# Causal attention: another order of the key tiles within each half of the queries

## The diff under test

The key tiles of each half are taken from both ends in turn: 0, 7, 1, 6, 2, 5, 3, 4 for the high half and 0, 3, 1, 2 for the low half, instead of in ascending order. The widths of the blocks' steps become, in the high half, 512 and 128, 512 and 256, 512 and 384, 512 and 512; in the low half 512 and 128, 384 and 256. Before they were 512 and 512, 512 and 512, 512 and 384, 256 and 128; and 512 and 384, 256 and 128. GpSimd adds the first seven high steps (six additions, the first of steps 0 and 2), where it added the first six (five additions); TensorE sums the last high step (512 wide), where it summed the last two (256 and 128). Every second step of the high half is now masked.

```diff
-    steps = [(ch, j) for ch in reversed(range(QC)) for j in range((ch + 1) * CT)]
+    HALVES = tuple(reversed(range(QC)))
+    steps = []
+    for ch in HALVES:
+        tiles = (ch + 1) * CT
+        for j in range(tiles // 2):
+            steps += [(ch, j), (ch, tiles - 1 - j)]
...
-    ADDS = LONG - 3
...
+    MASKED_STEPS = [k for k, (ch, j) in enumerate(steps) if j >= ch * CT]
+    ADDED_STEPS = (2, 1, 3, 4, 5, 6)
+    ADDS, MASKS = len(ADDED_STEPS), len(MASKED_STEPS)
...
             for t in range(NG):
+                mask(t, 1)
+                add(t, 2)
                 add(t, 1)
-                add(t, 2)
-                mask(t, 4)
+                mask(t, 3)
                 add(t, 3)
+                add(t, 4)
                 mask(t, 5)
-                mask(t, 6)
-                add(t, 4)
+                add(t, 5)
                 mask(t, 7)
-                mask(t, 8)
-                add(t, 5)
-                mask(t, 9)
-                mask(t, 10)
-                mask(t, 11)
+                add(t, 6)
+                for k in range(LONG, NSTEP):
+                    mask(t, k)
...
-                if 2 * p < FIRST:
-                    pe.wait_ge(exp_done, 2 * (NSTEP * t + 2 * p + 2))
-                else:
-                    pe.wait_ge(masked, masked_upto(t, 2 * p + 1))
+                pe.wait_ge(masked, masked_upto(t, 2 * p + 1))
...
-                for k in range(ADDS + 1, LONG):
-                    off = offset(k)
-                    for h in range(HG):
-                        last = nc.tensor.matmul(bank_of(use)[h * HD:(h + 1) * HD, off:], ones[:], prob[:, buffer_of(t, k), h, off:], start=False, stop=k == LONG - 1)
+                k = LONG - 1
+                off = offset(k)
+                for h in range(HG):
+                    last = nc.tensor.matmul(bank_of(use)[h * HD:(h + 1) * HD, off:], ones[:], prob[:, buffer_of(t, k), h, off:], start=False, stop=True)
```

More of the change, by code:

```diff
@@ L663, in attend @@
     RB = 3
-    ADDS = LONG - 3
     HOPS = 2
-    MASKS = QC * CT
-    FIRST = LONG - CT
-    assert QC == 2 and steps[LONG][1] == 0 and steps[FIRST][1] == CT
+    MASKED_STEPS = [k for k, (ch, j) in enumerate(steps) if j >= ch * CT]
+    ADDED_STEPS = (2, 1, 3, 4, 5, 6)
+    ADDS, MASKS = len(ADDED_STEPS), len(MASKED_STEPS)
+    assert QC == 2 and steps[0] == (1, 0) and steps[LONG] == (0, 0) and steps[2][1] < CT
     def heads_of(i, ch):
@@ L758, in masked_upto, with added_upto @@
         def masked_upto(t, k):
-            return MASKS * t + k - FIRST + 1
+            return MASKS * t + MASKED_STEPS.index(k) + 1
+        def added_upto(t, k):
+            return ADDS * t + (ADDED_STEPS.index(k) if k > 0 else 0) + 1
         def offset(k):
@@ L840, in add @@
                 total, off = added[t % 2], offset(k)
-                if k < FIRST:
+                if k in MASKED_STEPS:
+                    pool.wait_ge(masked, masked_upto(t, k))
+                else:
                     pool.wait_ge(exp_done, 2 * (NSTEP * t + k + 1))
-                else:
-                    pool.wait_ge(masked, masked_upto(t, k))
-                if k == 1:
+                if k == ADDED_STEPS[0]:
                     if t > 1:
@@ L849, in add @@
                 else:
-                    pool.wait_ge(added_up, ADDS * t + k - 1)
+                    pool.wait_ge(added_up, added_upto(t, k) - 1)
                     so_far = total[:, :, off:]
@@ L889, in exponents @@
                     kb = before % NSTEP
-                    if kb <= ADDS:
-                        act.wait_ge(added_up, ADDS * (before // NSTEP) + max(kb, 1))
+                    if kb < LONG - 1:
+                        act.wait_ge(added_up, added_upto(before // NSTEP, kb))
                     else:
@@ L1026, in weigh @@
                     pe.wait_ge(o_copied, 2 * t + 1)
-                if 2 * p < FIRST:
-                    pe.wait_ge(exp_done, 2 * (NSTEP * t + 2 * p + 2))
-                else:
-                    pe.wait_ge(masked, masked_upto(t, 2 * p + 1))
+                pe.wait_ge(masked, masked_upto(t, 2 * p + 1))
                 for k in (2 * p, 2 * p + 1):
                     ch, j = steps[k]
-                    off, end = offset(k), j == (ch + 1) * CT - 1
+                    off, end = offset(k), k in (LONG - 1, NSTEP - 1)
                     for h in range(HG):
                         part = slice(h * HD, (h + 1) * HD)
-                        last = nc.tensor.matmul(ps_o[part, off:], v_sb[t % SLOTS][:, j, part], prob[:, buffer_of(t, k), h, off:], start=j == 0, stop=end)
+                        last = nc.tensor.matmul(ps_o[part, off:], v_sb[t % SLOTS][:, j, part], prob[:, buffer_of(t, k), h, off:], start=k in (0, LONG), stop=end)
                 last.then_inc(weighed, 1)
```

## The program it belongs to

```python
scores = jnp.einsum('bhqd,bhkd->bhqk', q, k) / math.sqrt(hd)
causal = jnp.tril(jnp.ones((l, l), bool))
scores = jnp.where(causal, scores, -jnp.inf)
att = jax.nn.softmax(scores, axis=-1)
out = jnp.einsum('bhqk,bhkd->bhqd', att, v)
```

## The kernel as it stood

| | before |
|---|---|
| time, median of 3 | 3147.96 us (3146.01 to 3149.09) |
| the profiled execution | 3142.79 us, its span 3140.9 us |
| TensorE busy | 2902.5 us (92%) |
| VectorE busy | 1466.6 us (47%) |
| GpSimd busy | 1374.5 us (44%) |
| ScalarE busy | 1045.4 us (33%) |
| mean granted TensorE clock | 0.963 |

### Profiler output for the unedited kernel

One profiled execution on the slowest core, in us unless ns is written; L12 is line 12 of the kernel. 1 busy time (PEld: TensorE's weight loads), 2 busy tenths in 40 slices (PEclk: granted clock), 3 DMA queues, 4 the chain that ended last, 5 costly groups with the idle time before them and its releaser, 6 DMA issues. The chain is left out here.

```text
span 3140.9 us, 46110 instructions
## 1 busy us (share of the span) xinstructions
PE 2902.5 (92%) x16692; PEld 2043.8 (65%) x16692; DVE 1466.6 (47%) x3029; ACT 1045.4 (33%) x1442; POOL 1374.5 (44%) x701
## 2 busy tenths in 40 slices
PE   3999899989998999699999999999999869999997
PEld 2888788868887888455555555555555456767774
DVE  4121221131213111466666666666666256666664
ACT  1222312121122121155555555555555421112111
POOL 2221322242224121377766776777767613233332
PEclk7999999999999999699999999999999989999997
DMA  6444342333323543735545455555544164434431
GB/s 229 174 167 154 127 161 107 133 134 134 134 107 130 192 167 149 159 85 120 121 110 112 109 112 114 120 121 120 116 112 109 51 177 130 125 107 126 135 114 54
DMA packets 149741, 404.89 MB, mean 129 GB/s; under 512 B 17356, under 2 KB 52612, under 8 KB 148568
## 3 DMA queue, kind: packets, MB, share of 16 engines
q1 hardware_dynamic: 119272, 292.83, 27.5%
q10 hardware_dynamic: 30320, 110.15, 16.7%
HBM read 271.20 MB, written 131.20 MB: 128 GB/s over the span
## 5 line engine op out<-in xcount | busy, mean ns | idle before, releaser
L896 ACT ACTIVATE prob<-ps_s 128x1024 f32<-128x1024 f32 (+3 forms) x768 | 596.3, 812 | 447.3 <-PE ps_s L1017 361.8
L609 PE MATMUL ps_u<-h_hi,w_hi 128*128 128x512 f32 x1536 | 604.7, 394 | 0.0
L609 PE MATMUL ps_u<-h_hi,w_lo 128*128 128x512 f32 x1536 | 600.0, 391 | 0.0
L609 PE MATMUL ps_u<-h_lo,w_hi 128*128 128x512 f32 x1536 | 599.9, 391 | 0.0
L424 POOL TENSOR_TENSOR w_lo<-w_raw,w_hi 128x1024 fp32r<-128x1024 f32 x96 | 231.0, 2407 | 842.3 <-ACT w_hi L471 842.3
L852 POOL TENSOR_TENSOR added<-added,prob 128x2048 f32<-128x2048 f32 (+1 forms) x128 | 550.5, 4300 | 15.4 <-ACT prob L896 15.1
L987 PE MATMUL ps_r<-k_st,q_st 96*128 96x512 f32 (+2 forms) x1536 | 504.7, 387 | 37.0 <-DMA v_sb<-v_tok 27.5
L1017 PE MATMUL ps_s<-q_st,k_st 97*128 97x512 f32 (+2 forms) x1536 | 458.1, 380 | 24.0 <-ACT prob L896 15.4
L939 DVE TENSOR_REDUCE part_high<-ps_r 128x1 f32<-128x512 f32 x512 | 337.7, 687 | 194.3 <-PE ps_r L987 186.2
L546 DVE SCALAR_TENSOR_TENSOR qk_lo<-ps_u,bias_col,qk_hi 128x512 fp32r<-128x512 f32 x128 | 96.1, 751 | 671.9 <-ACT qk_hi L447 671.9
L987 PEld LDWEIGHTS ps_r<-k_st,q_st 96*128 96x128 f32 x1536 | 275.9, 194 | 191.7 <-issue 83.6
(11 more groups left out here) (159 smaller groups left out, 2980.0 us busy)
## 6 DMA issues: line engine op xcount, KB each, us to landing
q_st<-qk_split ACTq DMA_DIRECT2D x90, 512.0 KB, 7.7
k_st<-qk_split ACTq DMA_DIRECT2D x90, 512.0 KB, 13.7
w_raw<-w_cols SPq DMA_DIRECT2D x72, 512.0 KB, 3.5
qk_split<-qk_hi SPq DMA_DIRECT2D x64, 512.0 KB, 2.7
qk_split<-qk_lo SPq DMA_DIRECT2D x64, 512.0 KB, 3.4
xn<-in_L_attn_x SPq DMA_DIRECT2D x8, 2048.0 KB, 13.0
v_tok<-v_out SPq DMA_DIRECT2D x32, 512.0 KB, 2.7
wm<-in_L_wmod SPq DMA_DIRECT2D x8, 2048.0 KB, 8.7
```

The lines of the kernel that those rows point to most:

```text
L609: last = nc.tensor.matmul(ps_u[u % 2][:], w[:, m, k], h[:, k, tok], start=k == 0 and j == 0, stop=k == KT - 1 and j == 2)
L896: nc.scalar.activation(prob[:, buffer_of(t, k), 2 * pair:2 * pair + 2, off:], ps_s[pair][:, :, off:], ACT.Exp, scale=SCALE).then_inc(exp_d ...
```

## On the chip

Run time went up by 1.6%.

The changed kernel takes 3198.68 us (median of 4 runs, 3193.8 to 3201.75) against 3148.15 us before: 50.5 us more, a ratio of 1.016 with a 95% interval of 1.0142 to 1.0178. The forecast had the direction and far too little of it.

What follows compares the result with a forecast made beforehand. TensorE's waiting in the attention was taken to bound the kernel: 1.2 + 0.6 + 0.1 - 1.1 = 0.8 us a group, 26 us over 32 groups, about 19 us after overlap, so 3167 us, range 3128 to 3190.

Steps and rivals of the forecast that it cites:

- the credit: Last block of a group: longer weighing lets the shift land and VectorE catch up, nearly all of 0.54 and 0.56 us back.
- TensorE's waits decide: Attention stage: TensorE runs an in-order program, nothing else is full, so what counts is how long it stands waiting.
- GpSimd has slack: Attention stage: GpSimd has room to spare and adds slightly less after the change; no time was put on it.
- the waits for exponents grow by 1.8 us a group: TensorE's waits for ScalarE's exponents: 1.2 us more from narrow second steps, about 0.6 us more behind the load issues.
- 1.2 for wide steps first in every block: Blocks beginning wide go from four to five, the sixth 384 wide: exponent waits rise from 3.4 to 4.6 us a group.
- 0.6 for the loads: After step 4, ScalarE's load issues stop exponents for 2.62 us; narrower weighing covers less, about 0.6 us more waiting a group.
- The 0.1 us for the wide sum: TensorE's high sum: one 512-wide step instead of 256 and 128 costs perhaps 0.1 us a group.
- overlap takes a quarter: Net loss over all groups: overlapping waits may take a quarter of 26 us, leaving about 19 us.

## Afterwards

### Why the prediction was wrong

It forecast 3167 us, 19 us more; 50.5 us came, outside its range. The main cause of the measured outcome is one block in six: the block behind ScalarE's seven load issues. With these issues moved elsewhere in both orders of the tiles, the distance between them fell from 50.5 to 22.8 us, and of the six stretches of a group, each from one block's weighing to the next block's, only that one shrank by more than 0.01 us in the changed kernel, from 6.42 to 5.46 us.

The step that failed most is the credit. The prediction took 1.1 us a group, 35 us over 32 groups, off the loss, because the longer weighing ahead of a group's first block would end the waits for the shift transfer (0.54 us) and for VectorE's maxima (0.56 us). Next to nothing came back; this is read from rows, and no run takes it out by itself.

- That TensorE's waits decide, and that GpSimd has slack: right. TensorE's idle time in the attention rose by 44.0 us of the 49.9. Its weight loads waited 0.4 us for GpSimd before, between 1400 and 2400 us, and no such wait is listed after.
- That the waits for exponents grow by 1.8 us a group (1.2 for wide steps first in every block, 0.6 for the loads): right as a sum, and that by luck. They went from 91.0 us in a stretch of 1000 us at 37.05 us a group, 3.37 us a group, to 135.7 us at 38.69, 5.25 us: 1.88 more. But the block behind the loads took 1.55 of it (0.58 to 2.13 us), the other five stretches together 0.37, so one term was too small by nearly as much as the other was too large.
- The 0.6 us for the loads counted only the first wait behind them, which did grow by 0.65 us (0.50 to 1.15) in the groups read. It left out that both steps of that block are now 512 wide, so ScalarE, already late, has 3.87 us of exponents to give where it had two narrow steps; the second step waited 0.87 and 0.39 us in place of 0.16. In time, the changed order's group is 1.64 us longer with the loads there and 0.62 us longer with them moved in both orders, so they cost 1.02 us a group more than before. How much of this is the narrower weighing ahead and how much the two wide steps wasn't tried apart.
- The narrow second step was a true cost, but a smaller one than its 1.2 us: where a narrow step was put first in two blocks, on top of the moved loads, the second block of the high half came down by 0.43 us and its wait from 0.73 to 0.18 us; the third gained 0.03 us in the mean, as a wait for the copy of the sums took the place. In total the kernel went from 3172.85 to 3158.57 us.
- That 1.1 us come back: wrong. The shift's wait did leave the list of the weight loads, but TensorE's matmuls had stood idle for it only 1.6 us in 1000 us, 0.06 us a group, where the weight loads waited 14.5 us. VectorE's wait for the low maxima stayed, 15.1 us before and 15.8 us after; in the groups read it stood 0.42 us ahead of the first block and then 0.51 us inside it. VectorE's waits as a whole fell from 65.9 to 40.6 us, and that too gave no time: the matmuls' idle time for VectorE went from 0.8 to 0.3 us. The stretch in which the credit was to come, from the last block of a group to the first of the next, grew by 0.73 us, while its columns alone are estimated at 0.63 us.
- The 0.1 us for the wide sum was 0.21 (1.04 against 0.83 us).
- That overlap takes a quarter, which it took off the net: near, for the waits for exponents. Of their 1.88 us more, 1.43 us a group show as idle time of the matmuls (9.3 us in 1000 us before, 45.9 after).

Counted in the matmuls' idle time, 1.43 - 0.08 + 0.21 = 1.56 us a group stand against the 1.64 us measured. Without the credit the prediction's own terms, 1.2 + 0.6 + 0.1 less a quarter, give 1.4 us a group, 46 us. So the direction and the kind of wait were seen, and the forecast lost its size on a wait of weight loads that was counted as time of TensorE.

About 28 us of the 50.5 go with the place of the loads, 14 to 18 us came back by turning two blocks round, and the wide sum is 0.21 x 32 = 7 us. This last figure is read from rows, not taken out by itself.

The Trainium skill, "DMA: Bandwidth & Descriptors", section "Rules for kernel authors", says that spreading DMAs over the issuing engines doesn't help bandwidth and only saves sequencer issue time. Here the place of the issue time was what mattered: on ScalarE's queue the seven issues take 1.28 + 1.72 + 0.46 = 3.46 us. Bandwidth doesn't tell the two orders apart, since the loads of q and k land in about the same times (7.7 and 13.7 us before, 7.5 and 13.6 after).

### What to carry to other kernels

Before steps are paired for balance, look at what else stands in the in-order queue of the engine that serves them: a run of DMA issues on ScalarE is a hole in its exponents (2.62 us here), and putting two wide steps and a narrower weighing next to it cost 1.02 us a group. In a pair, what counts is not only the sum of the two widths but the order: a second step waits for the first one's exponents and has only its own work to cover that, so a narrow step was better first than second (0.43 us in one block), unless something else was there to wait for (0.03 us in the other). Before a wait of weight loads is counted as time to be given back, look at how long the matmuls stood idle for the same release: here 1.6 us against 14.5.

### What was not expected of the hardware

The time of a load issue on ScalarE's queue isn't fixed. Three issues of the same kind took 1.28 us in the changed kernel and, in the kernel with the loads split and the narrow step first, 2.52 us in the group shown:

```profile
2036.44 2.52 ACTq L781 DMA_DIRECT2D q_st<-qk_split  x3
2038.98 0.73 ACTq L781 DMA_DIRECT2D k_st<-qk_split  x1
2039.82 0.60 ACT L892 ACTIVATE sums<-ps_r 128x512 f32<-128x512 f32 x1 [2.79 <-PE ps_r L1063]
```

The copy of the sums behind them starts at 2039.82 us, and this is the 0.83 us that TensorE's row matmul waited for. The long issues go with the new place of the loads: in one piece, no issue between 1400 and 2400 us took over 0.76 us in either order; split, single ones took up to 2.59 us. In the kernel shown here the gain of the third block goes with them: in the 10 groups of 27 whose first four issues each took at most 0.89 us, the stretch took 7.72 to 7.74 us, and in the 17 with an issue of 1.27 us or more it took 7.80 to 9.07 us. What makes an issue longer there wasn't tried.
